# Layer 1's first rotated keys placed half by transfers and half by VectorE, and a new order of the feed-forward groups

### What does this kernel compute?

```python
# layer 1, xn = layernorm(x); attention with 16 heads
qs, ksem = x @ wq_sem, x @ wk_sem                      # 16 x 64
qg, kg = _rope(x @ wq_geo), _rope(x @ wk_geo)          # 16 x 64, halves rotated:
    # concatenate([x1 * cos - x2 * sin, x1 * sin + x2 * cos])
v = x @ wv                                             # 16 x 128
scores = g * (qs . ksem) / 8 + (1 - g) * (qg . kg) / 8 # g = sigmoid(gate_logit), causal
out_attn = softmax(scores) @ v @ wo

# mixture of experts
routing = softmax(x @ gate_w.T); topk_w, topk_idx = top_k(routing, 4)
comb = zeros((T, 32)).at[arange(T)[:, None], topk_idx].add(topk_w / sum(topk_w))
sh = silu(x @ shared_gate_w.T) * (x @ shared_up_w.T)   # hidden 512
out = sigmoid(x @ shared_expert_gate_w.T) * (sh @ shared_down_w.T)
for e in range(32):                                    # hidden 96 each
    out += comb[:, e:e+1] * (silu(x @ gate_e.T) * (x @ up_e.T)) @ down_e.T
x = x + out_attn + out
```

### What was edited?

The second half of group 0's rotated keys is now placed by both: the first half of the rotation (`rot[..., 0, :]`) by four transfers, the second by four copies of VectorE. VectorE waits before its first two products of a KR only for GpSimd's first result of the KR before, and for the second result ahead of the third product. Of the ten feed-forward groups, the shared ones are now the first and the last. The planner lets an up product (MU) start when HT of two groups before is done, no longer its DN, and places an expert group's MU only after the routing is known. The planner's durations and needs follow the split of MK. No arithmetic changes but the order in which the groups are summed.

```diff
@@ -74,7 +74,8 @@
 SHG = 2
 NM = SHG + NEG
 GW, SW = EG * DMOE, SH // SHG
-HIDDEN_WIDTH = [SW] * SHG + [GW] * NEG
+HIDDEN_WIDTH = [SW] + [GW] * NEG + [SW]
+SHARED = {0: 0, NM - 1: 1}
 L1_BANKS = 5
 NPROBS = 2
 KEYS_BY_VECTOR, QUERIES_BY_VECTOR = {(0, 1)}, {0}
@@ -1126,11 +1127,11 @@
         sp.dma_start(self.ring[:, n % self.NRING, :], d[name][g]).then_inc(self.ring_in[n % self.NRING], 16)
 
     def load_gu(self, sp, d, m):
-        src = d["gu_shared"][m] if m < SHG else d["gu1"][m - SHG]
+        src = d["gu_shared"][SHARED[m]] if m in SHARED else d["gu1"][m - 1]
         sp.dma_start(self.gu[:, m % 2, 0:KT * 2 * HIDDEN_WIDTH[m]], src).then_inc(self.gu_in[m % 2], 16)
 
     def load_down(self, sp, d, m):
-        src = d["down_shared"][m] if m < SHG else d["down1"][m - SHG]
+        src = d["down_shared"][SHARED[m]] if m in SHARED else d["down1"][m - 1]
         sp.dma_start(self.down[:, m % 2, 0:HIDDEN_WIDTH[m] // P * D], src).then_inc(self.down_in[m % 2], 16)
 
     def early_loads(self, sp, d):
@@ -1167,9 +1168,6 @@
     done, free, orders, pending, uses = {}, {}, {}, [], []
     bank_free = {n: 0.0 for n in range(L1_BANKS)}
 
-    def mover(g, c):
-        return "dve" if (g, c) in KEYS_BY_VECTOR else "sp"
-
     def mu(w):
         return 2 * KT * w * 4 / 2400
 
@@ -1199,7 +1197,7 @@
         if n in ("KS", "KR"):
             return [("pool", ("W", s[1])), ("dve", ("T", s[2]))] + ([("pe", ("T", 1))] if s == ("KS", 0, 0) else [])
         if n in ("Q", "R", "MU"):
-            return [("dve", ("T", NC - 1))]
+            return [("dve", ("T", NC - 1))] + ([("dve", ("route", 1))] if n == "MU" and s[1] not in SHARED else [])
         if n == "T":
             return [("dve", ("norm", s[1]))] + ([("dve", ("T", s[1] - 1))] if s[1] else [])
         if n == "HT":
@@ -1208,7 +1206,8 @@
             return [("act", ("HT", s[1]))]
         if n in ("SC", "SA"):
             g = s[1] // (HG // 2 if n == "SC" else HG)
-            need = [("dve", ("QS", g)) if g in QUERIES_BY_VECTOR else ("sp", ("MQ", g))] + [(mover(g, c), ("MK", g, c)) for c in range(NC)]
+            need = [("dve", ("QS", g)) if g in QUERIES_BY_VECTOR else ("sp", ("MQ", g))] + [("sp", ("MK", g, c)) for c in range(NC)]
+            need += [("dve", ("MK", g, c)) for c in range(NC) if (g, c) in KEYS_BY_VECTOR]
             need += [("act", ("KS", g, c)) for c in range(NC)]
             u = SCORES.index(s)
             return need + ([("dve", SCORES[u - 2])] if u >= 2 else [])
@@ -1233,7 +1232,9 @@
             k = s[1] * NC + s[2] - 1
             return [("pool", ("KR", k // NC, k % NC))] if k >= 0 else [("dve", ("T", NC - 1))]
         if (e, n) == ("pool", "KR"):
-            return [(mover(s[1] - 1, s[2]), ("MK", s[1] - 1, s[2]))] if s[1] else [("sp", ("own", 0))] if s[2] else []
+            if (s[1] - 1, s[2]) in KEYS_BY_VECTOR:
+                return [("sp", ("MK", s[1] - 1, s[2])), ("dve", ("MK", s[1] - 1, s[2]))]
+            return [("sp", ("MK", s[1] - 1, s[2]))] if s[1] else [("sp", ("own", 0))] if s[2] else []
         if (e, n) == ("pool", "W") and s[1] <= 1:
             return [("pool", ("KR", 0, 1)) if s[1] else ("dve", ("norm", 0))]
         if s == ("route", 1):
@@ -1242,12 +1243,14 @@
             return [("dve", ("QS", s[1] - 1))]
         if (e, n) == ("dve", "QS") and s[1] >= 2 and s[1] - 2 not in QUERIES_BY_VECTOR:
             return [("sp", ("MQ", s[1] - 2))]
+        if (e, n) == ("sp", "MK") and s[1:] in KEYS_BY_VECTOR:
+            return [("dve", ("KR",) + s[1:])]
         if (e, n) == ("sp", "MK") and s[1] >= 2:
             return [("pe", ("SA", (s[1] - 1) * HG - 1))]
         if (e, n) == ("act", "MU") and s[1] >= 1:
             return [("dve", ("G", s[1] - 1))]
         if (e, n) == ("dve", "G"):
-            return [("dve", ("route", 0 if s[1] < SHG else 1))] + ([("pe", ("HT", s[1] - 2))] if s[1] >= 2 else [])
+            return [("dve", ("route", 0 if s[1] in SHARED else 1))] + ([("pe", ("HT", s[1] - 2))] if s[1] >= 2 else [])
         if (e, n) == ("dve", "SA") and s[1] >= NPROBS:
             return [("pe", ("TA", s[1] - NPROBS))]
         if (e, n) == ("dve", "SC") and s[1] >= NPROBS:
@@ -1283,8 +1286,10 @@
                 out.append(split(s[1] + 2))
             return out
         if n == "KR":
-            return [[("dve", s, 2.4, (0, 1)), ("pool", s, 2.6, ()), 
-                     (mover(*s[1:]), ("MK",) + s[1:], 3.5 if s[1:] in KEYS_BY_VECTOR else 7.0, ())]]
+            chain = [("dve", s, 2.4, (0, 1)), ("pool", s, 2.6, ())]
+            if s[1:] in KEYS_BY_VECTOR:
+                return [chain + [("dve", ("MK",) + s[1:], 1.8, ())], [("sp", ("MK",) + s[1:], 4.9, ())]]
+            return [chain + [("sp", ("MK",) + s[1:], 7.0, ())]]
         if n == "Q":
             if s[1] in QUERIES_BY_VECTOR:
                 return [[("act", s, 1.5, ()), ("dve", s, 1.2, (0,)), ("dve", ("QS", s[1]), 2.8, ())]]
@@ -1337,7 +1342,7 @@
             e, s, dur, freed = entry[2][0]
             orders.setdefault(e, []).append(s)
             done[e, s] = at + dur
-            free[e] = at + ((5.2 if s[0] in ("MK", "MQ") else 0.4) if e == "sp" else dur)
+            free[e] = at + ((2.7 if s[1:] in KEYS_BY_VECTOR else 5.2 if s[0] in ("MK", "MQ") else 0.4) if e == "sp" else dur)
             for part in freed:
                 bank_free[entry[3][part]] = at + dur
             start(entry[2][1:], at + dur + LAT, entry[3])
@@ -1374,7 +1379,7 @@
             if not stream:
                 continue
             s = stream[0]
-            if s[0] in ("MU",) and s[1] >= 2 and ("pe", ("DN", s[1] - 2)) not in done:
+            if s[0] in ("MU",) and s[1] >= 2 and ("pe", ("HT", s[1] - 2)) not in done:
                 continue
             if s[0] in ("KS", "KR") and s[1] >= 2 and ("pe", ("SA", (s[1] - 1) * HG - 1)) not in done:
                 continue
@@ -1569,7 +1574,7 @@
                     _, g, c = step
                     if g >= 2:
                         sp.wait_ge(scored, (g - 1) * HG // 2 * PAIR_SCORES)
-                    for half in range(2):
+                    for half in range(1 if (g, c) in KEYS_BY_VECTOR else 2):
                         sp.wait_ge(key_rot, 2 * (g * NC + c) + half + 1)
                         for i in range(HG):
                             sp.dma_start(keys[g % 2][geo_rows(i, half), i, c * CH:(c + 1) * CH],
@@ -1748,19 +1753,20 @@
                     dve.wait_ge(l1.table_in, 32)
                     wait_full(dve, step, 1)
                     if n >= 1:
-                        dve.wait_ge(key_rot, 2 * n)
+                        dve.wait_ge(key_rot, 2 * n - 1)
                     nc.vector.tensor_tensor(prod[:, 0, :], a, cos[:, cols], ALU.mult).then_inc(key_prod, 1)
                     nc.vector.tensor_tensor(prod[:, 1, :], b, sin[:, cols], ALU.mult).then_inc(key_prod, 1)
+                    if n >= 1:
+                        dve.wait_ge(key_rot, 2 * n)
                     nc.vector.tensor_tensor(prod[:, 2, :], a, sin[:, cols], ALU.mult).then_inc(read_out(step, 0), 1)
                     nc.vector.tensor_tensor(prod[:, 3, :], b, cos[:, cols], ALU.mult).then_inc(read_out(step, 1), 1)
                 elif name == "MK":
 
                     _, g, c = step
                     dve.wait_ge(key_rot, 2 * (g * NC + c + 1))
-                    for half in range(2):
-                        for i in range(HG):
-                            nc.vector.tensor_copy(keys[g % 2][geo_rows(i, half), i, c * CH:(c + 1) * CH],
-                                                  rot[i * HF1:(i + 1) * HF1, c, half, :]).then_inc(geo_out[c], 16)
+                    for i in range(HG):
+                        nc.vector.tensor_copy(keys[g % 2][geo_rows(i, 1), i, c * CH:(c + 1) * CH],
+                                              rot[i * HF1:(i + 1) * HF1, c, 1, :]).then_inc(geo_out[c], 16)
                 elif name == "Q":
                     g = step[1]
                     tile = [place(step)[:, n * NQ:(n + 1) * NQ] for n in range(4)]
@@ -1807,8 +1813,8 @@
                     dve.wait_ge(gated_done, m + 1)
                     dve.sem_inc(read_out(up, 0))
                     wait_full(dve, up, 1)
-                    parts = [(slice(0, w), half_gate[:, 0:1])] if m < SHG else [
-                        (slice(e * DMOE, (e + 1) * DMOE), comb[:, (m - SHG) * EG + e:(m - SHG) * EG + e + 1])
+                    parts = [(slice(0, w), half_gate[:, 0:1])] if m in SHARED else [
+                        (slice(e * DMOE, (e + 1) * DMOE), comb[:, (m - 1) * EG + e:(m - 1) * EG + e + 1])
                         for e in range(EG)]
                     for cols, weight in parts:
                         last = nc.vector.scalar_tensor_tensor(hidden[:, m % 2, cols], hidden[:, m % 2, cols], weight,
```

### Where does the old version spend its time?

The page is one execution under the profiler, slowest core; times in us unless marked ns, Lnnn a source line. Parts: engine busy times, 40 slices in busy tenths (PEclk is TensorE's granted clock), DMA queues, the critical chain, the costliest instruction groups (busy, mean ns, idle before and its releaser), DMA issues. The chain is left out here.

```text
span 413.8 us, 6868 instructions; the slowest of 8 cores (406.8 to 413.8 us)
## 1 busy us (share of the span) xinstructions
PE 377.9 (91%) x2614; PEld 256.8 (62%) x2614; DVE 251.9 (61%) x536; ACT 188.5 (46%) x361; POOL 58.6 (14%) x48
## 2 busy tenths in 40 slices
PE   0497998999999999999997978999999997999996
PEld 0386887877545535447465754885675874576764
DVE  3949995788869758760038786677162562345251
ACT  1333661156757767755742451575253361332011
POOL 0334404510000000000002243333000220000000
PEclk9998998999999999998999998999999999999999
DMA  7904644301133033003705154624130134504161
GB/s 204 323 27 143 216 124 124 86 3 51 32 76 79 4 78 75 8 2 97 267 6 191 34 180 163 164 80 126 42 102 2 51 109 119 217 1 154 38 229 52
DMA packets 17241, 42.20 MB, mean 102 GB/s; under 512 B 4380, under 2 KB 6956, under 8 KB 16952
## 3 DMA queue, kind: packets, MB, share of 16 engines
q1 hardware_dynamic: 17208, 41.75, 33.1%
HBM read 33.09 MB, written 4.33 MB: 90 GB/s over the span
## 5 line engine op out<-in xcount | busy, mean ns | idle before, releaser
L877 DVE TENSOR_REDUCE b_maxes<-bank 128x2 f32<-128x1024 f32 (+2 forms) x96 | 87.0, 953 | 21.7 <-PE bank L932 13.9
L848 ACT ACTIVATE work<-bank 128x512 f32<-128x512 f32 x125 | 69.0, 596 | 41.6 <-PE bank L932 32.3
L1034 PE MATMUL bank<-work,v_all 128*32 128x512 f32 (+3 forms) x336 | 40.2, 495 | 0.0
L1904 POOL TENSOR_TENSOR d_wk_lo<-wk_raw,spare 128x1024 fp32r<-128x1024 f32 x4 | 9.7, 2436 | 156.1 <-DVE acc L269 137.2
L1940 PE MATMUL bank<-xT_hi,spare 128*128 128x512 f32 x64 | 26.0, 406 | 1.6 <-DVE xT_lo L1552 1.6
L1828 DVE CUSTOM_DVE_ANT_0 work<-bank,work 128x512 f32<-128x512 f32 x24 | 16.5, 689 | 16.8 <-PE bank L2016 7.3
L1010 PE MATMUL bank<-xT_hi,xT_lo 50*128 50x512 f32 (+3 forms) x120 | 25.6, 426 | 0.2 <-ACT work L848 0.2
L1974 PE MATMUL bank<-work,xqT 128*128 128x384 f32 (+1 forms) x80 | 25.6, 467 | 0.2 <-DVEq L1890 0.2
L1940 PE MATMUL bank<-xT_hi,d_wk_lo 128*128 128x512 f32 x64 | 25.3, 395 | 0.0
L1940 PE MATMUL bank<-xT_lo,spare 128*128 128x512 f32 x64 | 25.2, 393 | 0.0
L1672 ACT COPY heads<-bank 128x512 f32<-128x512 f32 x16 | 9.4, 587 | 34.0 <-PE bank L2025 34.0
(11 more groups left out here) (209 smaller groups left out, 823.2 us busy)
## 6 DMA issues: line engine op xcount, KB each, us to landing
work<-in_gu SPq DMA_DIRECT2D x8, 768.0 KB, 5.8
work<-in_down SPq DMA_DIRECT2D x8, 384.0 KB, 3.5
wk_raw<-in_w_k SPq DMA_DIRECT2D x4, 512.0 KB, 4.0
work<-in_w_q SPq DMA_DIRECT2D x4, 512.0 KB, 8.4
work<-in_w_v SPq DMA_DIRECT2D x4, 512.0 KB, 3.8
work<-x SPq DMA_DIRECT2D x32, 64.0 KB, 2.2
work<-in_w_o SPq DMA_DIRECT2D x4, 512.0 KB, 4.4
v_all<-x SPq DMA_DIRECT2D x24, 64.0 KB, 2.1
```

The costliest lines, as they stand in the source:

```text
L848: nc.scalar.activation(probs(head, n), bank[:, E_BANK + t % 3, :], ACT.Exp, scale=SCALE0).then_inc(exped, 1)
L877: last = nc.vector.tensor_reduce(maxes[:, p % 2, c, :, i], bank[:, first:first + 2, col:col + w], AX_X, ALU.max, negate=True)
L1034: last = nc.tensor.matmul(bank[32 * h:32 * h + 32, values_bank(g, c), first - c * CH:end - c * CH], v_all[:, j, g * GH + h, :], src, start ...
```

### How fast was the old version?

| what | value |
|---|---|
| time, median of 3 runs | 414.63 us (414.56 to 414.96) |
| the profiled execution: its own time | 415.63 us |
| its span on the slowest core (core 3) | 413.8 us; cores 406.8 to 413.8 us |
| TensorE busy (PE) | 377.9 us, 91% of the span |
| VectorE busy (DVE) | 251.9 us, 61% |
| ScalarE busy (ACT) | 188.5 us, 46% |
| GpSimd busy (POOL) | 58.6 us, 14% |
| mean granted TensorE clock, core 3 | 0.984 |

### What was expected?

TensorE was taken to bound layer 1, nearly always busy apart from a hole where the change acts. Terms 2.8 + 0.8 + 0.5 - 1.0 = 3.1 us gave 411.5 us, between 409.2 and 414.4 us.

### Did it help?

The kernel now needs 1.6% less time.

The changed kernel takes 408.39 us (median of 5 runs, 408.05 to 409.04) where the kernel before took 414.56 to 416.11 us beside it: a ratio of 0.9841, 95% interval 0.9821 to 0.9862. The profiled execution took 408.57 us and its slowest core 406.7 us. Executions in which the cores of one die ran at a much lower clock are left out of all times and comparisons.

What follows compares the result with a forecast made beforehand.

Steps and rivals of the forecast that it cites:

- The hole: Ahead of layer 1's first scores, TensorE would stand about 1.4 us instead of 4.2: 2.8 us gained.
- The clock: In the 3.7 us after the first scores' wait, a shorter hole may keep the clock up: 0.8 us gained.
- Waits filled at the end: At the kernel's end, looser up-product rule fills some 0.57 us waits and the last group is lighter: about 0.5 us gained.
- New waits: Elsewhere in the kernel, a new order of every engine costs some waits: an estimated 1 us lost.
- The way in which the kernel could have been slower: Before the first scores, deferred product's 1.85 us stays uncovered and key transfers land late: about 416.0 us; slower 0.14.

### Why the change gained twice what was forecast

The main cause of the measured outcome is one hole in TensorE's work, ahead of layer 1's first scores, together with the clock that fell behind it. The hole went from 4.21 to 1.27 us, and the granted clock in the 3.7 us behind it from 0.57 to 1.00 on the slowest core; the fall had cost 1.6 to 2.6 us a core. From the start of the router product, the last one ahead of the first up product, to the end of the span a core took 171.2 to 172.7 us before and takes 166.9 to 167.3 us now.

Four measurements hold this up. They were made on a chip where the kernel before took 412.6 us. With all eight copies left to VectorE and the new order kept, the hole was 3.1 us, the clock fell on five of eight cores, and the kernel took 412.0 us. With the keys split and the old order of the groups, the hole was 2.3 us, the clock fell on three cores, and it took 411.8 us. With the new order and the split, but the next group's keys moved behind the scores, the hole was 4.05 us, the clock fell on all cores, and it took 413.6 us, no better than before. With the old order and products that nobody reads in the hole, no step came earlier but the clock stayed up on all cores. The mean span of the eight cores, which does not depend on which core is slowest, was 408.8 us for the kernel before and 407.2, 406.3, 409.3 and 407.4 us in these four.

Point by point:

- **The hole, said to gain 2.8 us: right.** It was forecast from VectorE's copies halved (3.57 to 1.77 us) and the freed banks taken by 2.8 us of the next group's keys in place of an up product of 1.85 us. It gained 2.94 us, step by step as said; about 0.1 us of it is VectorE's earlier start on the rotated keys, which the forecast left out. The key transfers landed in time.
- **The clock, counted at half of 1.6 us: this step failed.** The forecast took 0.8 us for a clock that a shorter hole may keep up. The mechanism was right, the term was mis-sized twice. The clock did not half recover, it did not fall at all on any core; and 1.6 us is the least that it cost, 2.6 us on three of the cores, 2.0 us on average (with the keys split and the old order, cores at full clock take 161.3 us from the first scores to the end; the kernel before took 163.0 to 163.9 us, its late transfer left out). The forecast had read one core.
- **Waits filled at the end by a looser rule for up products and a lighter last group, said to gain 0.5 us: wrong in its reason.** The four waits for ScalarE's copies of the transposed hidden units are all there (2.3 us before, 2.2 us now), and the planner gives the same list for every engine with the old and the new rule. The lighter last group moves work from the end, it does not remove it. Some 0.5 us was gained that none of the terms places (see below); whether it belongs here stays open.
- **New waits, said to cost 1 us: right in size, by luck.** The forecast named no wait. One of 0.85 us came, TensorE waiting for VectorE to empty a bank of transposed attention weights.
- **Put at nothing in the forecast: what only the slowest core carried. This failed too.** The time is that of the slowest of eight. Core 3 of the kernel before carried 1.5 us of waiting for a late transfer and a fall of the clock ahead of layer 1 that the slowest core of the changed kernel had not (its router product came 1.36 us earlier). The two slowest cores differ by 7.1 us: 1.4 ahead of layer 1, 2.9 the hole, 1.6 the clock, 1.5 the late transfer, less 0.85 for the new wait, and 0.5 that I cannot place. Most of that 0.5 lies in TensorE's busy time: behind the first scores it is 154.7 us on core 5 of the changed kernel and 156.1 us on core 5 of the kernel with the keys split and the old order, 1.4 us less, where a key block (2.78 us) exchanged for an up product (1.73 us) explains 1.05. The mean core gained 4.6 us at first (409.0 us in the profile of the kernel before, 404.4 in the runs of the change) and 5.0 us when the unedited change was measured again beside the kernel before (408.9 against 415.2 us). So 1.5 to 2 us of the first 6.5 us look like the luck of the slowest core: with the mean core's 4.6 us alone the changed kernel would have taken about 410.0 us, inside the forecast range. The measured times don't prove that: the ratio of that second measurement, 0.9879 with an interval from 0.9823 to 0.9934, agrees with both readings.

The way in which the kernel could have been slower (transfers held up behind 373 GB/s of weight loads, the hole uncovered) did not come: the place of the deferred up product was taken from 241.87 us on, and VectorE's copies, not the transfers, ended the hole.

Why the fall of the clock depends on the core is told in part by the Trainium skill. "TensorE: Matmul & The Clock Gate", section "What's actually happening", says that the chip sets one of two rates by how busy TensorE has recently been, and that it looks at this on a beat of its own, so that one kernel can meet it differently from run to run. The runs agree as far as they go: behind a hole of one and the same length, 2.3 us, in the kernel with the keys split and the old order, the clock of three cores fell and that of the other five did not, within one execution.

### What carries over to other kernels?

Price a hole of TensorE by its length and by the granted clock behind it, and read that clock on every core, not on one. A wait that one engine ends can be shortened from two sides: give half of that engine's copies to an idle queue, and free the banks that keep other work out of the hole. Here the first alone was worth 2.5 us to the mean core, the second alone 1.6 us, and both together 4.6 to 5.0 us, as the hole was then short enough for the clock to stay up on every core. For a metric that is the slowest of eight cores, compare the mean core too, and look for waits that only the slowest core has, before a term is sought for every microsecond.

### What did the runs show of the hardware?

- Whether the clock falls behind a hole differs from core to core at middle lengths. In one profiled execution of each kernel it fell on no core at 0.35 and 1.3 us, on three of eight at 2.3 us, on five at 3.1 us, on all at 4.1 and 4.2 us. The granted clock goes between 1.00 and half (0.50 to 0.65 as the mean of the 3.6 to 5.3 us behind the hole), that is, between 2.4 and 1.2 GHz.
- One and the same small transfer can land late: the last of a batch of key transfers took 4.3 us on core 3 of the kernel with the filled hole and 2.0 us on core 2 of the same execution, and the scores waited 1.84 and 0.27 us. In the kernel before only core 3 waited for it (1.5 us), with the hole filled all eight cores did (0.3 to 1.8 us), and with the keys split and the old order kept, none.
